# First bank of attention scores copied to SBUF and shifted by GpSimd, with the running maximum folded one bank earlier

### What is the reference?

```python
scores = jnp.einsum('bqd,bkd->bqk', qp, kp) * scale      # qp from _layernorm(x)
probs = jax.nn.softmax(scores, axis=-1)
ctx = jnp.einsum('bqk,bkd->bqd', probs, vp)
x = x + jnp.tanh(g_xattn[0]) * (jnp.einsum('bqd,ed->bqe', ctx, Wo) + bo)
x = x + jnp.tanh(g_ffn[0]) * _L0_ffn_ref(_layernorm(x, axis=-1), ...)
```

### Which lines change?

ScalarE now copies bank 0 into one of two new SBUF tiles, `first_bank`, with no use of `tops`. GpSimd adds `less_max` to that copy (`less_first`, at the head of its step); VectorE does it for the other five banks alone. The exponentials run in the order 1, 2, 0, 3, 4, 5. The halves of the maximum are folded after bank 4; bank 5 is then taken as two half-width maxima. The reduction of the maximum (`negated_max`) moves ahead of `statistics2` in VectorE's list. On TensorE the turn of the maximum stands after three weighting steps, not six, and the spread after ten, not thirteen.

```diff
# GpSimd
+            def less_first(b, par):
+                wait(pool, "less_max_ready", b + 1)
+                wait(pool, "pv_done", b - 1)
+                pool.tensor_tensor(probs_t[par][:, 0:2, :, :]..., first_bank[par][:, :]...,
+                                   less_max[:, :]....to_broadcast([128, 2, T * 128]),
+                                   ALU.add).then_inc(S["first_less"], 1)
             def step(b, half, par, has):
+                if has(-1):
+                    less_first(b - 1, 1 - par)
                 if has(-4):
                     scale_rows(b - 4, half - 2, par)
...
                 if splits(b):
                     split_low(b - 4, par, b - 5 if type(b) is not int else E)
# ScalarE
             def exponential(b, par, k):
-                wait(act, "less_done", PARTS * b + k + 2)
+                if k == 0:
+                    wait(act, "first_less", b + 1)
+                else:
+                    wait(act, "less_done", PAIRS * b + k + 1)
-            def keep_tops(b):
+            def keep_first(b, par):
                 wait(act, "scores_done", PARTS * b + 1)
-                wait(act, "max_step", PARTS * (b - 1) + PAIRS)
-                act.activation(tops[:, :], ps_s[:, 0:BANK], ACT.Copy).then_inc(S["tops_kept"], 1)
+                wait(act, "first_less", b - 1)
+                wait(act, "max_step", STEPS * (b - 2) + 1)
+                act.activation(first_bank[par][:, :], ps_s[:, 0:BANK], ACT.Copy).then_inc(S["tops_kept"], 1)
             def step(b, half, par, has):
                 if has(-1):
                     exponential_last(b - 1, 1 - par)
-                    for k in range(4):
+                    for k in (1, 2, 0, 3):
                         exponential(b - 1, 1 - par, k)
# VectorE
+            def fold_tops(b):
+                wait(dve, "max_step", STEPS * b + PAIRS - 2)
+                dve.tensor_tensor(tops_q[:, :], tops[:, 0:T * 128], tops[:, T * 128:], ALU.max).then_inc(S["max_step"], 1)
             def last_tops(b):
+                for c in range(2):
+                    block = ps_s[:, (PAIRS - 1) * BANK + c * T * 128:(PAIRS - 1) * BANK + (c + 1) * T * 128]
+                    ...
+                    dve.tensor_tensor(tops_q[:, :], block, tops_q[:, :], ALU.max).then_inc(S["max_step"], 1)
...
-                    for k in range(PAIRS):
+                    for k in range(1, PAIRS):
                         less(b - 1, 1 - par, k)
...
-                    more_tops(b, 4)
-                    more_tops(b, 5)
+                    more_tops(b, 4, tops)
+                    fold_tops(b)
                     last_tops(b)
+                    negated_max(b)
                 if has(-2):
                     statistics2(b - 2, par)
-                if has(0):
-                    negated_max(b)
# TensorE
-                    weigh(b - 1, earlier, 1 - par, 0, range(0, 6))
+                    weigh(b - 1, earlier, 1 - par, 0, range(0, 3))
                 if has(0):
                     turn_max(b)
...
-                    weigh(b - 1, earlier, 1 - par, 0, range(6, KC))
+                    weigh(b - 1, earlier, 1 - par, 0, range(3, 10))
                 if has(0):
                     spread(b)
...
                 if has(-1):
+                    weigh(b - 1, earlier, 1 - par, 0, range(10, KC))
                     weigh(b - 1, earlier, 1 - par, 1, range(KC))
```

More of the change, by code:

```diff
@@ L27, in flamingo_layer @@
     PARTS = PAIRS + 1
+    STEPS = PAIRS + 2
     A = D + 1
@@ L99, in flamingo_layer @@
         tops = sb("tops", [128, 2 * T * 128])
+        first_bank = [sb(f"first_bank{i}", [128, 2 * T * 128]) for i in range(2)]
         tops_q = sb("tops_q", [128, T * 128])
@@ L183, in flamingo_layer @@
                  "settled ones_ready const_ready matrix_ready pad_ready gates_ready bias_cols fold_done fold_ready "
-                 "scores_done tops_kept max_step max_turned neg_max_ready diag_ready spread_done less_max_ready less_done exp_done "
+                 "scores_done tops_kept first_less max_step max_turned neg_max_ready diag_ready spread_done less_max_ready less_done exp_done "
                  "stats_part stats_ready veps_ready rstd_ready shift_part shift_ready xn_ready xt_done xt_ready "
@@ L429, in reciprocal_std2 @@
                 pool.tensor_scalar(shift2[:, par, :], shift2[:, par, :], -1.0, None, ALU.mult).then_inc(S["shift2_ready"], 1)
+            def less_first(b, par):
+                wait(pool, "less_max_ready", b + 1)
+                wait(pool, "pv_done", b - 1)
+                pool.tensor_tensor(probs_t[par][:, 0:2, :, :].rearrange("p c t q -> p c (t q)"),
+                                   first_bank[par][:, :].rearrange("p (c q) -> p c q", c=2),
+                                   less_max[:, :].rearrange("p (o q) -> p o q", o=1).to_broadcast([128, 2, T * 128]),
+                                   ALU.add).then_inc(S["first_less"], 1)
             def keep_xn2_lo(b):
@@ L546, in exponential_last @@
             def exponential_last(b, par):
-                wait(act, "less_done", PARTS * b + 1)
+                wait(act, "less_done", PAIRS * b + 1)
                 act.activation(probs_t[par][0:KR, KF, :, :], probs_t[par][0:KR, KF, :, :], ACT.Exp).then_inc(S["exp_done"], 1)
             def exponential(b, par, k):
-                wait(act, "less_done", PARTS * b + k + 2)
+                if k == 0:
+                    wait(act, "first_less", b + 1)
+                else:
+                    wait(act, "less_done", PAIRS * b + k + 1)
                 act.activation(probs_t[par][:, 2 * k:2 * k + 2, :, :], probs_t[par][:, 2 * k:2 * k + 2, :, :], ACT.Exp).then_inc(S["exp_done"], 1)
-            def keep_tops(b):
+            def keep_first(b, par):
                 wait(act, "scores_done", PARTS * b + 1)
-                wait(act, "max_step", PARTS * (b - 1) + PAIRS)
-                act.activation(tops[:, :], ps_s[:, 0:BANK], ACT.Copy).then_inc(S["tops_kept"], 1)
+                wait(act, "first_less", b - 1)
+                wait(act, "max_step", STEPS * (b - 2) + 1)
+                act.activation(first_bank[par][:, :], ps_s[:, 0:BANK], ACT.Copy).then_inc(S["tops_kept"], 1)
             def spread_diagonal(b):
@@ L567, in keep_less_max @@
                 wait(act, "spread_done", b + 1)
-                wait(act, "less_done", PARTS * b)
+                wait(act, "less_done", PAIRS * b)
+                wait(act, "first_less", b)
                 act.activation(less_max[:, :], ps_small, ACT.Copy).then_inc(S["less_max_ready"], 1)
@@ L604, in step @@
                     exponential_last(b - 1, 1 - par)
-                    for k in range(4):
+                    for k in (1, 2, 0, 3):
                         exponential(b - 1, 1 - par, k)
                 if has(0):
-                    keep_tops(b)
+                    keep_first(b, par)
                 if has(-3):
@@ L714, in statistics, with more_tops @@
                 last.then_inc(S["stats_ready"], 1)
-            def more_tops(b, k):
+            def more_tops(b, k, before):
                 wait(dve, "scores_done", PARTS * b + k + 1)
@@ L720, in more_tops @@
                 else:
-                    wait(dve, "max_step", PARTS * b + k - 1)
-                dve.tensor_tensor(tops[:, :], ps_s[:, k * BANK:(k + 1) * BANK], tops[:, :], ALU.max).then_inc(S["max_step"], 1)
-            def last_tops(b):
-                wait(dve, "max_step", PARTS * b + PAIRS - 1)
-                dve.tensor_tensor(tops_q[:, :], tops[:, 0:T * 128], tops[:, T * 128:], ALU.max).then_inc(S["max_step"], 1)
+                    wait(dve, "max_step", STEPS * b + k - 1)
+                dve.tensor_tensor(tops[:, :], ps_s[:, k * BANK:(k + 1) * BANK], before[:, :], ALU.max).then_inc(S["max_step"], 1)
+            def fold_tops(b):
+                wait(dve, "max_step", STEPS * b + PAIRS - 2)
+                dve.tensor_tensor(tops_q[:, :], tops[:, 0:T * 128], tops[:, T * 128:], ALU.max).then_inc(S["max_step"], 1)
+            def last_tops(b):
+                for c in range(2):
+                    block = ps_s[:, (PAIRS - 1) * BANK + c * T * 128:(PAIRS - 1) * BANK + (c + 1) * T * 128]
+                    if c == 0:
+                        wait(dve, "scores_done", PARTS * b + PAIRS)
+                    wait(dve, "max_step", STEPS * b + PAIRS - 1 + c)
+                    dve.tensor_tensor(tops_q[:, :], block, tops_q[:, :], ALU.max).then_inc(S["max_step"], 1)
                 wait(dve, "scores_done", PARTS * b + PARTS)
-                wait(dve, "max_step", PARTS * b + PAIRS)
+                wait(dve, "max_step", STEPS * b + PAIRS + 1)
                 dve.tensor_tensor(tops_q[0:KR, :], ps_last[0:KR, :], tops_q[0:KR, :], ALU.max).then_inc(S["max_step"], 1)
@@ L829, in step @@
                 if has(0):
-                    more_tops(b, 1)
+                    more_tops(b, 1, first_bank[par])
                 if has(-3):
@@ L835, in step @@
                 if has(0):
-                    more_tops(b, 2)
```

(22 more changed lines are left out.)

### What does the profiler show before the change?

One profiled execution on the slowest core, in us unless ns is written; L12 is line 12 of the kernel. 1 busy time (PEld: TensorE's weight loads), 2 busy tenths in 40 slices (PEclk: granted clock), 3 DMA queues, 4 the chain that ended last, 5 costly groups with the idle time before them and its releaser, 6 DMA issues.

```text
span 370.0 us, 8754 instructions
## 1 busy us (share of the span) xinstructions
PE 342.3 (93%) x2304; PEld 301.3 (81%) x2305; DVE 264.6 (72%) x788; ACT 195.0 (53%) x514; POOL 176.1 (48%) x312
## 2 busy tenths in 40 slices
PE   6888999999999999999999999988896999999995
PEld 5778899889888888888888888967775888888784
DVE  2767777887888888888888887762575666666445
ACT  2364586584764846648567476365130554555420
POOL 7411233555655556564565632424470365656640
PEclk9999999999999999999999999999699899999999
DMA  6970541733606426155162350303112232332175
GB/s 213 312 233 3 179 138 41 236 89 134 205 24 213 127 93 213 39 188 157 63 219 66 128 181 18 101 0 96 48 58 58 57 91 84 86 85 80 50 267 189
DMA packets 45612, 44.98 MB, mean 122 GB/s; under 512 B 3088, under 2 KB 40096, under 8 KB 45584
## 3 DMA queue, kind: packets, MB, share of 16 engines
q1 hardware_dynamic: 43312, 39.97, 34.8%
q0 software_dynamic: 2272, 4.67, 3.8%
HBM read 36.87 MB, written 7.76 MB: 121 GB/s over the span
## 4 chain that ended last, share of the span: by engine, by line
PE 55%; DVE 18%; issue 11%; ACT 7%; POOL 4%; DMA 2%; SPq 1%; DVEq 1%; ACTq 1%; POOLq 0%
PE ps_o L1106 12%; PE ps_s L1070 12%; DVE tops L722 5%; PE ps_s L1348 5%; PE ps_s L1320 3%; DVE tops_q L726 3%; PE ps_s L1322 3%; PE ps_s L1321 3%; PE ps_s L1335 2%; PE ps_q L1149 2%; DVE probs_t_all L744 2%; ACT probs_t_all L552 2%; POOL rstd L424 1%; PE ps_s L1155 1%; PE ps_q L1088 1%
## 5 line engine op out<-in xcount | busy, mean ns | idle before, releaser
L1070 PE MATMUL ps_s<-q_t,ctx_raw 128*128 128x256 f32 x384 | 100.6, 383 | 1.4 <-ACT q_t L529 1.1
L1106 PE MATMUL ps_o<-ctx_rows_all,probs_t_all 128*128 128x129 f32 (+1 forms) x832 | 100.4, 274 | 0.0
L1106 PEld LDWEIGHTS ps_o<-ctx_rows_all,probs_t_all 128*128 128x128 f32 (+1 forms) x832 | 97.8, 191 | 1.8 <-issue 0.3
L1070 PEld LDWEIGHTS ps_s<-q_t,ctx_raw 128*128 128x128 f32 x384 | 66.3, 190 | 7.2 <-issue 1.7
L722 DVE TENSOR_TENSOR tops<-ps_s,tops 128x512 f32<-128x512 f32 x80 | 55.1, 689 | 10.4 <-PE ps_s L1070 5.1
L744 DVE TENSOR_TENSOR probs_t_all<-ps_s,less_max 128x512 f32<-128x512 f32 x96 | 58.7, 677 | 0.0
L552 ACT ACTIVATE probs_t_all<-probs_t_all 128x512 f32<-128x512 f32 x96 | 56.3, 623 | 0.4 <-DVE probs_t_all L744 0.4
L509 POOL DMA_INDIRECT token_y<-y_sorted,numbers x39 | 37.3, 958 | 35.6 <-DVE y_sorted L1004 18.8
L474 POOL DMA_INDIRECT sorted_x<-xs,row_new x32 | 33.0, 1032 | 35.0 <-DVE row_new L811 29.3
L563 ACT ACTIVATE spread_max<-ident,neg_max 128x128 fp32r<-128x128 f32 x32 | 11.1, 394 | 54.6 <-DVE neg_max L734 54.6
L685 ACT ACTIVATE ctx_raw<-ps_s 128x256 f32<-128x256 f32 x39 | 15.0, 384 | 28.8 <-PE ps_s L1322 28.8
(11 more groups left out here) (166 smaller groups left out, 674.4 us busy)
## 6 DMA issues: line engine op xcount, KB each, us to landing
ctx_raw<-ctx_t SPq DMA_DIRECT2D x16, 800.5 KB, 6.3
ctx_rows_all<-ctx_n SPq DMA_DIRECT2D x16, 768.0 KB
x_sorted<-sorted_x SPq DMA_DIRECT2D x39, 64.5 KB
w_raw<-expert_gu SPq DMA_DIRECT2D x8, 256.0 KB, 5.0
probs_t_all<-token_y SPq DMA_DIRECT2D x4, 512.0 KB, 7.0
out<-X SPq DMA_DIRECT2D x7, 256.0 KB, 2.9
X<-x SPq DMA_DIRECT2D x1, 1536.0 KB, 9.3
token_y<-y_sorted,numbers POOLq DMA_INDIRECT x39, 2.2
```

The costliest lines, as they stand in the source:

```text
L1070: last = pe.matmul(ps_s[:, c * T * 128:(c + 1) * T * 128], ctx_raw[par][:, c * 128:(c + 1) * 128], q_t[par][:, :], start=True, stop=True)
L1106: last = pe.matmul(ps_o[:, t * A:(t + 1) * A], probs_t[par][0:n, c, t, :], ctx_rows[par][0:n, c, :], start=(c == 0), stop=(c == KC - 1))
```

### How long did it take before?

| what | value |
|---|---|
| median of 3 runs (lowest to highest) | 373.43 us (373.01 to 374.47) |
| profiled execution, and its span | 371.81 us, 370.0 us |
| busy in the span: PE, DVE, ACT, POOL | 93%, 72%, 53%, 48% |
| VectorE adds `less_max` to a bank (L744) | 96 times, 677 ns each |
| VectorE running maximum of a bank (L722) | 80 times, 689 ns each |
| ScalarE exponential of two blocks (L552) | 96 times, 623 ns each |
| start of `less_max` in two neighbouring steps without a split | 61.05 and 75.72 us |
| TensorE turns the maximum (L1088) | waited 6.2 us in 12 steps |

### What did the forecast say?

TensorE was taken as almost always busy, with a ring through all steps just behind it. Delays of 24 us in nine steps and 5 us in some six others, less slack, gave about +27: 400 us, range 384 to 410.

### Did it help?

The edit cost 10.0% of the run time.

The changed kernel took 414.37 us (median of 4 runs, 408.33 to 415.69) against 373.8 us before: ratio 1.0997, 95% interval 1.0908 to 1.1085. The profiled execution is the shortest of the four (408.33 us, span 406.6 us, mean granted clock 0.947, before 0.986); the other three had clocks of 0.932 to 0.942. The ratio is taken over the faster runs alone (of six runs of the changed kernel on record, the three from 408.33 to 413.29 us), so it is smaller than 414.37 divided by 373.8.

What follows compares the result with a forecast made beforehand.

Steps and rivals of the forecast that it cites:

- the two delays: In the ring: statistics2 1.2 us later on VectorE, and ScalarE waiting 1.5 us for GpSimd's less_first; 2.7 us in nine steps.
- a ring that all steps share: Logits to maximum, turn, spread, less_max, exponentials, copies, logits: a second limit just behind TensorE; whatever lengthens it is paid nearly in full.
- statistics2 behind the reduction of the maximum: VectorE's list: statistics2 starts at 134.99 instead of 133.78 us, 1.2 us later; ScalarE's second normalization moves by as much.
- GpSimd's addition to bank 0 behind the split of the weights: GpSimd's list, nine steps: less_first ends near 125.9 us, ScalarE wants the bank at 124.4, so it waits 1.5 us.
- The sum at full clock: Attention steps: 2.7 us in nine steps with a split, 24 us, plus 5 us in some six others, less a little slack.
- the predicted 27: Whole kernel: the net loss in us, from 24 in nine steps and 5 in some six others, less a little slack.
- the 5: Some six steps without a split: less_first comes in time; of statistics2's 1.2 us perhaps 0.8 shows, 5 us in all.
- Folding before bank 5 does not shorten VectorE's chain.: VectorE's end of the maximum: the earlier fold does not make the maximum ready sooner; no gain counted.
- The earlier turn: TensorE, turn three weighting steps sooner: saves at most its 6.2 us of waits, and only if the maximum were ready earlier.
- the rival: Follow-up runs' other theory: TensorE is held by the earlier turn of the maximum and the fold feeding it; no chance given.
- The way to the other side: TensorE's own work hides both delays, the spread leading the scores by three weighting steps more; half of 6.2 us gained: 370 us.
- The VectorE work that was taken away after less_max: VectorE after less_max: 0.68 us of work less, but ScalarE paces that part, so it brings nothing.

### Why was the prediction wrong?

The prediction was slower, 400 us (384 to 410); the kernel took 414.37 us against 373.8. The direction and the two delays were right, and the sum left out one term.

**The main cause: two operations put behind others in the lists of VectorE and GpSimd lengthened a ring that all steps share (scores, maximum, turn, spread, less_max, exponentials, ScalarE's copies, the next scores), and the granted clock of TensorE fell behind the waits.** Moving the two operations ahead in their lists, with the rest of the change kept, brought the kernel from 414.37 to 375.41 us, 39.0 of the 40.6 us; its ratio to the kernel before went from 1.0997 to 1.0066.

- **statistics2 behind the reduction of the maximum.** The prediction said that the second normalization, and the exponentials behind it, start 1.2 us later. Measured from the start of less_max, the normalization began at 1.48 us instead of 0.54: 0.94 us. With statistics2 ahead again and nothing else altered the kernel took 386.91 us.
- **GpSimd's addition to bank 0 behind the split of the weights.** Predicted: a wait of 1.5 us in nine steps. Measured: 13.3 us in nine, 1.48 us each; the addition took 1.26 us, the split 1.28. With the addition ahead of the split and nothing else altered the kernel took 380.97 us.
- **The sum at full clock.** Predicted 2.7 us per step with a split, nine of them; measured 17.3 us against 15.1, that is 2.2, or about 20 us. The two delays come to 2.4; some of it came back on VectorE, as told below. The steps without a split added 3.7 us where 5 were predicted: 2.4 up to the first split and 1.3 after the last. Together 23.5 us against the predicted 27. That the 5 came out near is partly luck: the prediction gave it to statistics2 alone, but two of these steps took 14.90 and 15.02 us with statistics2 put back, and 14.98 and 14.99 with TensorE's order put back, as long as in the changed kernel (14.97 and 14.99). Only with the two operations moved ahead and TensorE's order put back did they fall to 14.23 and 14.36. So either the place of statistics2 or the earlier turn is enough to hold such a step near 15.0 us, and the prediction had only the first.
- **The step that failed: the sum had no term for TensorE's clock.** It used rows at full clock, although the 2.7 us that it added to every step with a split meant that TensorE would stand still about that long. In the profiled execution five of these nine steps ran part of their length at half clock and took 18.9 to 20.6 us; nine steps took 168.48 us, 12.8 more than nine times 17.3. With the 23.5 us of the delays that makes 36.3 of the 36.6 us by which the profiled span grew (370.0 to 406.6). The median is 6 us above the profiled execution; the other runs had a lower mean clock (0.932 to 0.942 against 0.947), but no trace shows in which steps. That this term comes from standing still is shown: with 28 matmuls of constants put on TensorE in the same waits, and all delays kept, the kernel took 399.37 us, and each of the eight steps with a filled wait kept the clock, while the one whose wait stayed empty in that run lost it (18.8 us, clock 0.91). The Trainium skill ("TensorE: Matmul & The Clock Gate", section "What's actually happening") says that the throttled state is the default and that activity releases it; the trace of the changed kernel is in line with it: 1.00 up to a wait of 2.16 us, 0.50 some 2 us after its end, and 1.00 again after TensorE had worked on.
- **"Folding before bank 5 does not shorten VectorE's chain."** Wrong, though small. The fold took 0.88 to 0.91 us before in seven of the nine steps with a split, and 0.42 us after, so the stretch from the maximum of bank 4 to the last maximum went, in such a step, from 2.94 to 2.52 us in spite of one more instruction. Why the fold was longer before is not shown (see the end).
- **The earlier turn.** The prediction said that it could save TensorE up to 6.2 us if the maximum were ready. It was not, and the wait doubled to 12.3 us. What that is worth depends on what limits. In the changed kernel, TensorE's order put back alone gave 419.51 us: TensorE then stood still in one piece of 2.9 us before the routing matmuls, and in the profiled execution the clock fell in eight steps and not five. With the two delays gone, the order put back took the kernel from 375.41 to 368.67 us. So the rival, that the earlier turn made the kernel slow, is refuted for the measured loss, and true of the 6.7 us that show once the ring is short.
- **The way to the other side** that the prediction named, that TensorE's work hides both delays, did not occur: before its routing matmuls TensorE waited 2.2 us for one of ScalarE's copies (xn_hi) in each step with a split.

What was left of the change with statistics2 and GpSimd's addition moved ahead and TensorE's order put back, that is bank 0 on GpSimd and the fold before bank 5, is a gain of 1.2%: 368.67 us against 372.18 (ratio 0.9885, interval 0.9845 to 0.9926). Which of the two brings it was not tried apart; the trace points to the fold: in the mean of the nine steps with a split, each 0.41 us shorter, the stretch with the fold is 0.37 us shorter, and the way from less_max to that stretch 0.17, while what follows it is 0.13 longer. The VectorE work that was taken away after less_max, which the prediction put at nothing, would show in those 0.17.

### What carries over to other kernels?

When work moves to an engine with slack, look at what stands ahead of it in that engine's list at the time when its result is wanted: here the addition's own 1.26 us were free and its place behind a 1.28 us split was not. In a pipeline in which every engine works in order, follow the ring from step to step; a delay in it costs in every step, and the place where it shows (here TensorE's waits) can be moved about without any gain. And where a forecast lets TensorE stand still for two microseconds or so in each step, put a term for its clock in the sum: here it was 12.8 us in the profiled execution, against 23.5 for the delays themselves.

### What did the runs show of the hardware?

The clock did not fall after every wait of the same length: of nine steps with a wait of 2.08 to 2.27 us before the routing matmuls, four kept 1.00 throughout, the one with the longest wait among them, and five fell to 0.50. One kernel's runs spread from 408.33 to 415.69 us with mean clocks of 0.947 to 0.932; that they differ in how many steps fell is likely, but only one of them has a trace. In the kernels whose waits there were 1.2 us at most, no step with a split shows a fall.

VectorE's fold of two halves in SBUF took longer in some steps of the kernel before than in others. The fold in the two kernels (min/median/max in ns), first before and then after, and what GpSimd did at the fold of 132.43 us before:

```profile
L726 DVE TENSOR_TENSOR tops_q<-tops x16: 424/808/912, 17.8 to 236.6; 128x256 f32<-128x256 f32 x16
```

```profile
L743 DVE TENSOR_TENSOR tops_q<-tops x16: 424/425/669, 17.5 to 271.9; 128x256 f32<-128x256 f32 x16
```

```profile
131.98 0.96 POOL L474 DMA_INDIRECT sorted_x<-xs,row_new  x1 [0.30 <-issue]
132.96 0.96 POOL L448 TENSOR_TENSOR X<-X,b_vo 128x256 f32 x1
```

Before, in the ten steps with a fold of 0.58 to 0.91 us, GpSimd ended an indirect DMA during the fold and went straight on to add a bias; the fold ended 0.37 to 0.38 us after the bias began, and that addition took 0.94 to 0.96 us. Beside an indirect DMA alone (at 236.65 us) the fold took 0.42 us. After, the two touched at most at the end of the fold (0.42 us at 180.93, the bias from 181.20) and the addition took 0.73 to 0.76 us, but for one step in which the bias came first: it kept its 0.73 us from 29.31, and the fold from 29.65 took 0.67. The Trainium skill ("SBUF — State Buffer", section "SBUF: two separate sides") says that a VectorE operation with two SBUF inputs and a GpSimd operation that reads SBUF exclude each other on a shared port pair. The traces here neither confirm nor refute that: the later of the two, or both, are longer where they meet by more than an edge, but at 132.43 us a fold of 0.42 us would have ended before the bias began, so the records do not show which of GpSimd's operations held it. The cause stays open.
